# Copying projection tiles out of PSUM with ScalarE, and the order of work around the attentions

**Profiler page.** The page is one execution under the profiler, slowest core; times in us unless marked ns, Lnnn a source line. Parts: engine busy times, 40 slices in busy tenths (PEclk is TensorE's granted clock), DMA queues, the critical chain, the costliest instruction groups (busy, mean ns, idle before and its releaser), DMA issues.

```text
span 2112.6 us, 72609 instructions; the slowest of 8 cores (2097.7 to 2112.6 us)
## 1 busy us (share of the span) xinstructions
PE 1915.7 (91%) x26600; PEld 1099.3 (52%) x26600; DVE 1130.4 (54%) x2128; ACT 1351.0 (64%) x1755; POOL 1202.9 (57%) x1300
## 2 busy tenths in 40 slices
PE   3989999988889999998898999997989899999886
PEld 1546665544445666654443666654444466565442
DVE  3544444449544555545854555553884555455484
ACT  1358888845327888884533888887542588788560
POOL 0077777735137777763405777765430777777460
PEclk9999999999999999999999999999999999999995
DMA  8201000096502222239530223216841122221704
GB/s 190 72 12 22 14 13 13 24 230 201 138 21 62 73 73 73 72 100 243 172 118 11 72 73 82 73 53 158 252 149 62 32 74 81 72 72 42 201 1 169
DMA packets 52734, 193.58 MB, mean 92 GB/s; under 512 B 6446, under 2 KB 6574, under 8 KB 52146
## 3 DMA queue, kind: packets, MB, share of 16 engines
q1 hardware_dynamic: 42482, 153.27, 21.4%
q0 software_dynamic: 9920, 35.68, 10.3%
HBM read 163.75 MB, written 58.72 MB: 105 GB/s over the span
## 4 chain that ended last, share of the span: by engine, by line
PE 68%; DVE 12%; DMA 7%; issue 6%; POOL 4%; ACT 1%; DVEq 1%; SPq 0%; POOLq 0%; ACTq 0%
PE ps L365 21%; PE ps L413 19%; PE ps L351 12%; PE ps L322 9%; DMA wob<-wo 4%; DVE xu L752 3%; POOL qks L949 2%; DVE st6b L758 2%; PE ps L454 2%; DVE st6b L759 2%; DVE t L772 2%; PE ps L300 1%; PE ps L506 1%; ACT PT L673 1%; DMA pidx_s<-pidx 1%
## 5 line engine op out<-in xcount | busy, mean ns | idle before, releaser
L673 ACT ACTIVATE PT<-ps 128x1024 bf16<-128x1024 f32 (+3 forms) x1280 | 1088.6, 894 | 294.5 <-PE ps L351 276.4
L365 PE MATMUL ps<-PT,vsb 64*64 64x512 bf16 (+3 forms) x5120 | 669.7, 349 | 18.6 <-POOL PT L965 13.2
L365 PE MATMUL ps<-PT,ones_b 64*64 64x512 bf16 (+3 forms) x5120 | 671.4, 349 | 4.4 <-POOL PT L965 1.6
L413 PE MATMUL ps<-uT,wqkb 64*64 64x512 bf16 x7168 | 495.2, 381 | 2.7 <-issue 2.5
L949 POOL TENSOR_TENSOR qks<-qks,ropeB_s 128x512 f32<-128x512 f32 x256 | 329.4, 1287 | 241.5 <-DVE t1b L725 240.9
L365 PEld LDWEIGHTS ps<-PT,vsb 64*64 64x64 bf16 x5120 | 318.9, 105 | 115.2 <-issue 60.0
L365 PEld LDWEIGHTS ps<-PT,ones_b 64*64 64x64 bf16 x5120 | 319.2, 105 | 102.1 <-issue 52.2
L965 POOL TENSOR_SCALAR_AFFINE_SELECT PT<-PT 128x256 bf16<-128x256 bf16 x512 | 203.1, 409 | 182.0 <-ACT PT L673 152.5
L413 PEld LDWEIGHTS ps<-uT,wqkb 64*64 64x64 bf16 x7168 | 239.4, 107 | 106.2 <-issue 17.7
L733 DVE COPY nrm<-ps 128x512 f32<-128x512 f32 x128 | 88.5, 692 | 359.8 <-PE ps L365 337.1
L454 PE MATMUL ps<-wob,aT 128*128 128x512 bf16 x1024 | 243.7, 396 | 20.6 <-DMA wob<-wo 20.6
(11 more groups left out here) (100 smaller groups left out, 1899.6 us busy)
## 6 DMA issues: line engine op xcount, KB each, us to landing
xa<-x SPq DMA_DIRECT2D x64, 512.0 KB, 4.9
xu<-x SPq DMA_DIRECT2D x50, 512.0 KB, 9.2
xr<-x_d SPq DMA_DIRECT2D x48, 512.0 KB, 3.3
out<-xr SPq DMA_DIRECT2D x48, 512.0 KB, 3.0
x_d<-xu SPq DMA_DIRECT2D x42, 512.0 KB, 5.1
wqkb<-wqk POOLq DMA_DIRECT2D x32, 512.0 KB, 6.1
wvb<-wv POOLq DMA_DIRECT2D x16, 512.0 KB, 16.6
wob<-wo POOLq DMA_DIRECT2D x16, 512.0 KB, 17.2
```

The lines of the kernel that those rows point to most:

```text
L365: ins = e.matmul(bank(4 + total)[64 * h:64 * h + 64, sg:512], ones_b[r, :] if total else vsb[r, v:v + 64], PT[I % NPT][r, 512 * h + sg:512 ...
L413: ins = e.matmul(bank(6 + w)[m:m + 64, :], wqk[P % 2][rr, col:col + 64], uT[rr, c * S + qb * 512:c * S + qb * 512 + 512], start=(x == 0), ...
L673: e.activation(dst, src, AF.Exp, bias=-CSHIFT, scale=0.125).then_inc(s_exp, 1)
```

**Timings so far.**

| | before |
|---|---|
| median of 3 runs | 2112.57 us (2110.58 to 2114.84) |
| profiled execution, its own time | 2114.13 us |
| its span, slowest core (core 1) | 2112.6 us |
| spans of all cores | 2097.7 to 2112.6 us |
| granted TensorE clock, all cores | 0.963 to 0.965 of full speed |
| TensorE matmul busy | 1915.7 us (91%) |
| ScalarE busy | 1351.0 us (64%) |
| GpSimd busy | 1202.9 us (57%) |
| VectorE busy | 1130.4 us (54%) |
| HBM traffic, mean | 105 GB/s |

**Task.**

```python
x = x + attn(layernorm(x))      # 16 heads of 64, rotary positions, causal
x = x + ffn(layernorm(x))       # one of 8 experts for each sequence

# attn
qkv = einsum('bsd,ed->bse', x, W_qkv)
q, k = rope(q), rope(k)
attn = softmax(causal(q k^T / 8))
out = (attn v) W_o^T

# ffn
z = layernorm(x) * ln_g + ln_b
probs = softmax(batchnorm(mean over rows of z) @ Wr + br)
idx = argmax(probs)
y = (relu(z W_down[idx] + b_down[idx]) W_up[idx] + b_up[idx]) * probs[idx]
```

**Patch.**

- A pair of projection tiles of the attention is copied out of PSUM (banks 6 and 7) by one ScalarE instruction, which stands behind an exponential. VectorE shuffles and multiplies the pair in SBUF, one iteration later, with one instruction each. The banks come free with the copy. GpSimd's part moves one iteration later too.
- The two tables of the attention have other digits.
- The first eight projection tiles are issued among the last four value tiles, in banks 4 and 5; the expert's steps of the sequence before move two value tiles later.
- The queries and keys of even pairs, and four of the ten softmax tiles, change places in SBUF; the value weights are loaded after the attention and no longer within it.
- Most x tiles of the third stage are loaded when the output weights have landed. The first row tiles of the next sequence are loaded and normalised earlier.
- At the start, the batch-norm constants are made at value tile 9 and 10, and the first two projection weights are loaded after four transposes.

```diff
@@ -33,16 +33,16 @@
...
-    "00000013000030302000303012210002030002031101300220001301300103003302002310300100"
-    "03030013000220130001030120320003030300100303001300003210200030210310200032113000"
-    "00123001300013013001102030302002310310000303002020003210200030210310200030303000"
-    "02023001300012023000302012202003030201100303001300020011220020203023000303030300"
-    "0220000")
+    "00000130002033000003121013010021010102031203000310003023000300303030003030221000"
+    "10130012100020210300220203210001310100121202200130003101300033003012001311210010"
+    "00330001300030230002103031200212030000030203000130002300300303003102002210010013"
+    "02022001300021131000300203130002002020220303000310003023000303011130003030302111"
+    "0002000")
 SLOTS_PER_STEP = (
-    "00000033234100004425100011026062000806200011005212510001107160200021580001106223"
-    "30000521251000110242800001108160100026044000011082600003234400001103235300011080"
-    "44000052126000011053321200032380001108053000011044800003234400001102333401000224"
-    "05300011013210100233000011031480000123235000011014301430000000000000000000000000"
+    "00001412340100233330200110035170323231200110044032300110043113040122344011001232"
+    "05120521233001100623501010023335012324220110004211413032123500110033244011003321"
+    "34002332122101100531131201162601100533320110003212413013223500110033244012322411"
+    "01100062222201100233003014002331130101101100053122300000000000000000000000000000"
     "0000000")
 
...
@@ -206,16 +206,18 @@
     Dr = top[0]
     Er = Dr + 16384
     Fr = Er + 16384
-    qk = [[at(f"qk{i}{'qk'[w]}", [128, S], BF16, Dr + 8192 * i + 4096 * w)
+    qk = [[at(f"qk{i}{'qk'[w]}", [128, S], BF16, (Dr + 8192 if i else spare) + 4096 * w)
            for w in range(2)] for i in range(2)]
     wv = at("wvb", [128, DC * D], BF16, Dr)
     wqk = [at(f"wqkb{i}", [128, 2 * DC * 128], BF16, Er + 4096 * i) for i in range(2)]
-    qks = [at(f"qks{i}", [128, 512], F32, Er + 8192 + 2048 * i) for i in range(2)]
-    t1b = [at(f"t1b{i}", [128, 512], F32, Er + 12288 + 2048 * i) for i in range(2)]
+    qks2 = at("qks", [128, 1024], F32, Er + 8192)
+    t1b2 = at("t1b", [128, 1024], F32, Er + 12288)
+    qks = [qks2[:, 512 * i:512 * i + 512] for i in range(2)]
+    t1b = [t1b2[:, 512 * i:512 * i + 512] for i in range(2)]
     wo = at("wob", [128, DC * D], BF16, Er)
-    wdsel = at("wdsel", [128, DC * HE], BF16, Er + 8192)
+    wdsel = at("wdsel", [128, DC * HE], BF16, spare + 8192 + 4608 + 2048 + 128)
     PT = [at(f"PT{i}", [128, 1024], BF16, Fr + 2048 * i) for i in range(6)]
...
@@ -338,6 +341,12 @@
             if hi == DC:
                 ins.then_inc(s_qk, 1)
 
+        def qk_first(s, k):
+            m = s * NTIL + k
+            if k >= 2:
+                e.wait_ge(s_qkev, m - 1)
+            qkmm(m, 0, DC, 5 - k % 2)
+
         def scores(s, i):
             p, qb, j = STEPS[i]
             I = s * NS + i
...
@@ -375,6 +384,8 @@
             e.wait_ge(s_exp, I + 1)
             if diag(i):
                 e.wait_ge(s_msk, s * NDIAG + DIAG_AT[i] + 1)
+            if i == 0:
+                e.wait_ge(s_qkev, s * NTIL + TPP)
             if j == 0 and I > 0:
                 e.wait_ge(s_pvev, 2 * group(s, i))
             pv_rows(i, I, 0).then_inc(s_pvf, 1)
@@ -385,7 +396,8 @@
             pv_rows(i, I, 1).then_inc(s_pv, 1)
 
         def banks_free(s, n):
-            e.wait_ge(s_qkev, s * NTIL + TPP + 2 * NPROJ[n])
+            e.wait_ge(s_qkev, s * NTIL + TPP)
+            e.wait_ge(s_pcopy, s * NPROJ[-1] + NPROJ[n])
             if s > 0:
                 e.wait_ge(s_yev, 32 * (s - 1) + 2 * NUP[n])
 
...
@@ -535,21 +547,25 @@
                         route_logits(q)
                     if t == 6:
                         route_spread(q)
-                    if t == 8:
+                    if t == 10:
                         route_bias(q)
-                    if t == 9:
+                    if t == 11:
                         for tb in range(NQB):
                             hmm(q, tb)
-            e.wait_ge(s_wqk[(s * NPAIR) % 2], 16 * ((s * NPAIR) // 2 + 1))
+                if t == 12:
+                    e.wait_ge(s_wqk[(s * NPAIR) % 2], 16 * ((s * NPAIR) // 2 + 1))
+                    if q >= 0:
+                        e.wait_ge(s_hev, (q + 1) * NQB)
+                if 12 <= t < 15:
+                    qk_first(s, 2 * (t - 12))
+                    qk_first(s, 2 * (t - 12) + 1)
             e.wait_ge(s_u1T, (s + 1) * NT)
-            for k in range(TPP):
-                m = s * NTIL + k
-                if k >= 2:
-                    e.wait_ge(s_qkev, m - 1)
-                qkmm(m, 0, DC, 7 - k % 2)
+            qk_first(s, 6)
+            qk_first(s, 7)
             for it in range(NIT):
                 if it == 0:
                     e.wait_ge(s_vev, (s + 1) * NT)
+                    e.wait_ge(s_cst, 2)
                 if it < NS:
                     scores(s, it)
                 if PROJ[it] is not None:
...
@@ -599,6 +615,12 @@
             t = n % NT
             e.wait_ge(s_vmm, n + 1)
             e.copy(vsb[:, t * VW:(t + 1) * VW], bank(2 * (n % 2), 2)).then_inc(s_vev, 1)
+
+        def tiles_copy(s, r):
+            m = s * NTIL + 2 * r
+            e.wait_ge(s_qk, m + 2)
+            e.wait_ge(s_rope, m)
+            e.copy(t1b2[:, :], bank(6, 2)).then_inc(s_pcopy, 1)
 
         def rstd2(n):
...
@@ -635,12 +657,14 @@
             e.activation(hT[0:HE, tb * 512:(tb + 1) * 512], bank(4 + tb % 2)[0:HE, :],
                          AF.Relu, bias=bdsel[:, 0:1]).then_inc(s_hev, 1)
 
-        e.wait_ge(s_c, 16 * NCONST)
-        e.wait_ge(s_cst, 2)
-        e.activation(gA[:, :], cols[:, 4 * DC:5 * DC], AF.Ln,
-                     bias=epsc[:, 0:1]).then_inc(s_ln1, 1)
-        e.wait_ge(s_ln1, 1)
-        e.activation(gA[:, :], gA[:, :], AF.Exp, scale=-0.5).then_inc(s_cst, 1)
+        def bn_scale():
+            e.wait_ge(s_c, 16 * NCONST)
+            e.activation(gA[:, :], cols[:, 4 * DC:5 * DC], AF.Ln,
+                         bias=epsc[:, 0:1]).then_inc(s_ga, 1)
+            e.wait_ge(s_ga, 1)
+            e.activation(gA[:, :], gA[:, :], AF.Exp, scale=-0.5).then_inc(s_ga, 1)
+
+        e.wait_ge(s_cst, 1)
         for n in range(3):
             rstd1(n)
...
@@ -654,9 +678,11 @@
                 if q >= 0 and t == 5:
                     route_exp(q)
                 vev(n)
+                if s == 0 and t == 9:
+                    bn_scale()
                 if q >= 0 and t < 3:
                     zev(q * NT + 13 + t)
-                if q >= 0 and t == 9:
+                if q >= 0 and t == 11:
                     for tb in range(NQB):
...
+                if i in ENDS and ITEMS[ENDS[i]][0] == "P":
+                    tiles_copy(s, ITEMS[ENDS[i]][1])
             for t in range(NT):
                 n = s * NT + t
                 if t >= 3:
@@ -678,8 +706,8 @@
                 rstd2(n)
                 if t >= 1:
                     zcast(n - 1)
-                if s + 1 < BC and t >= NT - 4 and t < NT - 1:
-                    rstd1((s + 1) * NT + t - (NT - 4))
+                if s + 1 < BC and t in (1, 2, NT - 4):
+                    rstd1((s + 1) * NT + (t - 1 if t < 3 else 2))
         q = BC - 1
         zcast(q * NT + NT - 1)
         for t in range(13, NT):
...
@@ -718,12 +746,22 @@
         def qkev(m, b):
             k = m % TPP
             qb = k // 2
-            e.wait_ge(s_qk, m + 1 if m % NTIL < TPP else m // 2 * 2 + 2)
+            e.wait_ge(s_qk, m + 1)
             if m >= 2:
                 e.wait_ge(s_rope, m - 1)
             e.stream_shuffle(qks[m % 2][:, :], bank(b), SHUF16)
             e.tensor_mul(t1b[m % 2][:, :], bank(b),
                          ropeA[:, qb * 512:qb * 512 + 512]).then_inc(s_qkev, 1)
+
+        def tiles_turn(s, r):
+            qb = r % NQB
+            x = s * NPROJ[-1] + r - NQB + 1
+            e.wait_ge(s_pcopy, x)
+            e.stream_shuffle(qks2[:, :], t1b2[:, :], SHUF16).then_inc(s_shuf, 1)
+            e.wait_ge(s_shuf, x)
+            t = t1b2[:, :].rearrange("p (w f) -> p w f", w=2)
+            e.tensor_mul(t, t, ropeA[:, qb * 512:qb * 512 + 512].unsqueeze(1)
+                         .to_broadcast([128, 2, 512])).then_inc(s_qkev, 2)
 
         def pv_copy(s, i):
...
         evac1(0)
@@ -863,12 +903,19 @@
             q = s - 1
             for t in range(NT):
                 n = s * NT + t
+                if t == 13 and s == 0:
+                    e.wait_ge(s_rp, 32)
+                if 13 <= t:
+                    for k in range(2 * (t - 13), 2 * (t - 13) + 2):
+                        qkev(s * NTIL + k, 5 - k % 2)
                 if t + 1 < NT:
                     evac1(n + 1)
...
-                if t + 3 < NT:
+                if t + 3 < NT and (s == 0 or t > 0):
                     stats1(n + 3)
+                if s == 0 and t == 10:
+                    bn_affine()
...
@@ -878,32 +925,32 @@
```

(100 more changed lines are left out.)

**After the run.** Change in run time: +0.45%.

| | before | after |
|---|---|---|
| median of 5 runs | 2114.47 us | 2124.01 us |
| profiled execution, its own time | 2114.13 us | 2125.94 us |
| its span, slowest core | 2112.6 us | 2124.4 us |
| TensorE matmul busy | 1915.7 us | 1922.1 us |
| ScalarE busy | 1351.0 us | 1447.9 us |

The kernel became slower by 0.45%: the ratio after to before is 1.0045, with a 95% interval of 1.0033 to 1.0057.

What follows compares the result with a forecast made beforehand. The prediction took TensorE, busy 91% of the span, to bound the kernel, with long waits at joints and start. Gains of 66 us less 16 us for copies gave net 50 us: 2062 us expected, between 2030 and 2100.

Steps and rivals of the forecast that it cites:

- 66 us gained at the start and the joints: Start and stage joints: sum of five gains, 12 us, 12 us, 15 us, about 12 us and 15 us.
- 16 us lost to ScalarE's copies: Attentions: 112 PSUM copies fit ScalarE's idle time on average but add 16 us of TensorE waiting for exponentials.
- the constants: Start: ScalarE stands until 32.0 us for small constants; taking them off that path and holding back two weight loads gains 12 us.
- The wait for the gathered expert rows: Expert's rows: two more value tiles of time save about 12 of 19 us, in three of four places.
- The wait of transposes for the normalised tile: Joints: statistics move ahead of the joint, saving 12 of the other 25 us that transposes wait.
- The 20.6 us for the output weights: Four waits: output weights sent before most x tiles, value weights after them; 15 us gained.
- the 11.6 us for VectorE at the first projection tiles: Joints: first eight projection tiles among the last value tiles remove this wait and some GpSimd rotation; 15 us in all.
- The way to the other side: Attentions: each copy holds the next exponential and TensorE 0.7 us or more, 80 us in all; about 2130 us; slower 0.09.
- Its other half: Residual additions: x tiles held behind the output weights stop them; no separate size, part of the about 2130 us case.

Runs made afterwards that it cites:

- the narrow copies: The changed kernel with copies into two buffers and new tables, each copy taking only 64 of 512 columns per bank; 2054.63 us, ratio to before 0.9705.

**Why the prediction was wrong.**

The forecast was 2062 us, a gain of 50 us; the kernel lost 9.5 us. It was the sum of two parts, 66 us gained at the start and the joints and 16 us lost to ScalarE's copies. The first was nearly right and the second was far off.

- **Start, joints and end: 66 us forecast, 80 us measured.** The first scores come at 99.8 instead of 119.4 us (12 us had been counted for the constants alone). The wait for the gathered expert rows fell from 19.0 to 7.0 us (12 forecast, 12.0 measured). The wait of transposes for the normalised tile, apart from the first, fell from 24.9 to 13.4 us (12 forecast, 11.5 measured). The 20.6 us for the output weights and the 11.6 us for VectorE at the first projection tiles are gone from the list of waits. With VectorE's evacuation and the old tables put back, and all of this kept, the kernel took 2018.7 us, 4.4% less than before; its attentions were 17 us shorter too, a gain that the forecast had not counted.
- **The step that failed: "so the copies fit on average, but they stand in line between exponentials, ... I count 16 us more of that waiting".** TensorE's wait for exponentials grew by 44 us (32.8 to 77.1 us), another 17.9 us of waiting for banks that a copy had yet to empty came in, and TensorE was busy 32 us longer: the attentions grew by 92 us, from 1324.0 to 1415.6 us. The forecast priced a copy by its own 1 us against ScalarE's mean idle time and left out what the copy itself waits for. Its target buffer holds one pair of tiles, and the copy may start only when GpSimd has finished the pair before, 9.2 to 12.3 us after the start of that pair's own copy. The copies were 113.3 us busy, and ScalarE stood another 82.2 us ahead of them, 77.5 us of it for GpSimd at 37 of the 112 copies, with the exponentials behind them and TensorE behind those.
- **The main cause, shown:** with a second buffer for the copies, so that VectorE and no longer ScalarE waits for the rotation of the pair before, ScalarE's standing for GpSimd went to none, TensorE's wait for exponentials from 77.1 to 27.7 us, the attentions from 1415.6 to 1348.2 us, and the kernel from 2124.0 to 2073.4 us. So the single buffer that ScalarE's line had to wait for cost about 51 us, and it alone turned a gain of 1.7% (95% interval 1.0 to 2.4%) into a loss of 0.45%. Before the change VectorE had the same wait for GpSimd ahead of its work, but there it hardly showed: VectorE stood 1.2 or 1.3 us for it, once in each attention.
- **A part of that price is the clock.** In one stall of 4.5 us, from 714.9 to 719.4 us, the granted clock stood at 1.00 until 718.6 us and then at 0.50 until 722.0 us, 2.6 us of that with TensorE at work again. In the attentions TensorE was busy 1291.7 us with one buffer and 1271.9 us with two, with the same products. Busy time multiplied by the granted clock of each attention gives about 1259 and 1262 us, an estimate, so the 20 us between them fit the clock.
- **The tables were not priced at all.** They belong to the evacuation. The new tables with VectorE's evacuation put back took 2121.9 us: the next item then begins 2 or 3 iterations after a pair instead of 4 or 5, and TensorE stood 89 us for VectorE to empty the banks. The old tables with copies into two buffers took 2122.7 us, with 77.9 us of waiting for exponentials. Only the old tables with VectorE (2018.7 us) are free of both.
- **The 16 us for the copies came near one measurement by luck.** They were worked out from no row, and they stood for more waiting for exponentials. With the new tables that wait is 26.1 us with VectorE's evacuation and 27.7 us with copies into two buffers, so there the copies themselves show in it with less than 2 us. Cut from 1.01 to 0.26 us each, 84 us of ScalarE's time in all (most of every projection tile is left out then), they gave the attentions 16 us back, but with that wait still at 27.0 us.
- **The way to the other side that the forecast named, about 2130 us, came close to the time.** It had the place right, a copy that holds the next exponential and TensorE, but priced 0.7 us at each of 112 copies; the runs show the wait for GpSimd instead, up to 4.8 us at a third of them. Its other half, residual additions stopped by x tiles that come late, is small: TensorE waited 6.5 us for those additions.
- **What stays open:** of the 105 us between the change and the same kernel with VectorE's evacuation and the old tables (2018.7 us), the second buffer gives back 51 us and the narrow copies 19 us more, less certainly. The 36 us that are left, 26 us of them in the attentions, are not explained by a run. Set side by side, the traces differ by 10.6 us of TensorE's waits for tiles that GpSimd masks (14.7 against 4.1 us), by 10.0 us of waits for banks behind the expert's additions on VectorE, and by 9 us of TensorE's busy time (1266.1 against 1257.3 us); the new tables also cut the projections into 172 pieces instead of 132. No run separates these.

The wait reached TensorE through ScalarE's list: the exponentials behind a copy that stood 4.56 us for GpSimd started only after it, and TensorE's scores waited 4.53 us for them. The Trainium skill, in "TensorE: Matmul & The Clock Gate", section "Architectural detail: the array is 16× 32×32, not 1× 128×128", says that the queues of ScalarE and VectorE are strictly first in, first out; this case's trace agrees, with those 4.56 us.

**What to carry to other kernels.**

Before an instruction is put into the line of a busy engine, list what it waits for, and not only how long it runs: whatever stands behind it waits too, so a wait that was harmless on an engine with slack can reach the engine that sets the time. When one engine's work moves to another, count the buffers between them again; one more buffer was worth 51 us here. An order that was tuned around one way of emptying banks is part of that way: change one without the other only after timing all the pairs, and time the parts of a joined change apart, since here a gain of 4.4% was hidden under a loss of 105 us.

**What the hardware showed.**

- ScalarE's copy out of PSUM took 1.01 us for 1024 columns and 0.26 us for 128. The Trainium skill, in "VectorE: DVE Perf Modes", section "The TRN2 errata — SBUF-src ops pay a fixed extra latency per instruction", gives 172 cycles and one cycle per column at 1.2 GHz for ScalarE from PSUM to SBUF; an estimate from it is 0.997 and 0.250 us, and the measured 1.01 and 0.26 us agree.
- VectorE gained little by reading the pair from SBUF in one instruction each: 1326 ns for the shuffle and 1242 ns for the product of 1024 columns, against 736 and 675 ns for 512 columns from PSUM. Per pair that is 2.57 instead of 2.82 us.
- In the stall of 4.5 us most of the time at the lower clock fell on work and not on waiting: the granted clock was 1.00 from 714.9 to 718.6 us, in which TensorE had no products, and 0.50 from 718.6 to 722.0 us, in which it was busy 2.62 us.
